# First layer of a GNN kernel: one-hots in pairs, a row's turn and gate product at other places of the step, bias inside the product with W

## The chip, the cores and the metric

One core of a Trainium2 chip runs the whole program in one launch. The metric is the device time in microseconds of one execution. Engines are named as in the profile: TensorE (PE), VectorE (DVE), ScalarE (ACT), GpSimd (POOL) and SyncE (SP), which starts most of the transfers.

## The reference

`x` is 6250 x 256 in float32, with 200000 edges (`src`, `dst`) sorted by `dst`. Two layers follow each other, each fed with a normalised `x` and added to it. In the first, `segment_sum` adds the rows `xt[src]` of a node's edges:

```python
def _L0_gnn_ref(x, W, b, edge_index):
    src, tgt = (edge_index[0], edge_index[1])
    xt = jnp.einsum('ni,oi->no', x, W) + b
    out = jax.ops.segment_sum(xt[src], tgt, num_segments=num_nodes)
    deg = jax.ops.segment_sum(jnp.ones_like(tgt, dtype=x.dtype), tgt, num_segments=num_nodes)
    out = out / (deg + 1.0)[:, None]
    return out
...
x = x + _L0_gnn_ref(_layernorm(x, axis=-1), L0_gnn_W, L0_gnn_b, edge_index)
x = x + _L0_ffn_ref(_layernorm(x, axis=-1)[None], ...)[0]
```

The second layer computes gate scores (16 a node, `x @ W_gat`), sends them through a graph attention over 131072 further edges, takes the best two of four experts for each node, and adds the two experts' outputs (256 to 512, GELU, 512 to 256) with softmax weights. The bias `b` is not zero here.

## The kernel before, in words

**Stages.** Nodes lie in 49 tiles of 128 (the last one shorter). The stages are: the prelude (0 to about 187 us: `x` is normalised and multiplied by W, tables of the edges are built), the edge loop of the first layer (about 202 to 1068), a passage to the second layer, the attention (1145 to 2242), and the experts (2242 to the end). The change touches the first two.

**Prelude.** The 49 tiles go through in seven blocks of seven. For each, TensorE turns the normalised rows (`turn_row`, L892) and multiplies them by W in two products (`through_W`, L895 to L901). ScalarE and VectorE split the result into a high and a low fp16 part (`XR`; ScalarE's `high` at L714, VectorE at L1192), with a scale from the largest entry of W (`wsc`). The bias isn't in this product. VectorE prepares the edges' indices ahead (L1111 is its first operation that needs them).

**Edge loop.** A step handles one tile of 128 destination nodes; it gathers by multiplying. For the tile's edges, the one-hot of the destination within the tile (`Sl`, 128 wide) and the one-hot of a part of the source (`OHC`, 98 wide) are multiplied into a matrix of counts C (sources by destinations), and C times `XR` gives the sums. One step has 16 rounds k (SCN). In round k:
- VectorE (`one_hots`, L1320 to L1326) writes Sl (L1323) and OHC (L1325) for four chunks of 128 edges, into a ring of four buffers (RING). The last axis of both tiles counts the four chunks (CPS = 4), so the entries of one chunk lie 4 apart in memory: 8 bytes in fp16. `iota_four` and `iota_key` repeat each number four times to match.
- TensorE (`build`, L932 to L938) multiplies the four chunks (L937, Sl as moving or weight operand and OHC the other, 98 columns out), then ScalarE (`evacuate`, L729 to L732) copies the result from PSUM into C.
- TensorE then runs `dense` (L940 to L948): C of the step before times `XR`, three of the 49 source blocks a round and four in the last, two products each (L945 with 257 columns, L946 with 256).

49 tiles make 50 steps, since one tile takes two passes.

**Work that rides on the loop.** The tile that has been summed a step ago is finished in the same rounds, at places written out by hand. VectorE: `add_sums` at k 4 (L1331), `degrees` 5, `means` 6 (L1340, L1341), `add_mean` 7, `add_bias` 8 (L1349, adds bias x degree / (degree + 1)), moments 9 and 10, `look` 11 and 12, `normalise` 13 (L1371, L1372). ScalarE: `deviation` at k 9, `keep_xT` (L744) at 12, `keep_h` (L749, the gate scores `hst`) at 15. TensorE: `turn_xn` (L960, turns the finished normalised row tile) at k 11, `turn_edges(q + 1)` (L954, turns the next tile's edges, waits for their fetch) at 12, `h_product` (L967, rows times W_gat) at 14. Each engine works in its program's order; semaphores tie them.

**GpSimd** has one queue. In step q it runs `fetch(q)` (L631 to L637: waits until the edges before are turned, makes row indices, starts an indirect DMA of the edges into `eb`) and then `keep(q)` (L620 to L629: copies xT into AG at L626 and L627, waits for `hst_ready`, copies `hst` into H at L629). At the head of each step stand register loads for the loop's bounds and L647. `hst_ready` starts at 1, so `keep(q)` waits for the `keep_h` of step q - 1.

SP (L541 on) loads and stores a tile of `x` for each step, released by VectorE's `xnew_ready` (k 9), and reads weights for `look` (released at k 12).

Of the kernel before, what the change touches and what calls it, by code (L numbers as in the profile page):

```python
# [95 lines left out]
def gnn_moe(nc, x, src, dst, W, b, W_gat, att_src, att_dst, b_gat, ln_g, ln_b, W1, b1, W2, b2, edges, out):  # L96
# [25 lines left out]
    FIN = 10  # L122
# [7 lines left out]
    with ExitStack() as ctx:  # L130
# [55 lines left out]
        OHC = sb("OHC", [P, RING, KW, CPS], F16, g1)  # L186
        Sl = sb("Sl", [P, RING, P, CPS], F16, g1)
        iota_four = sb("iota_four", [P, P, CPS], F16, g1)
        iota_key = sb("iota_key", [P, KW, CPS], F16, g1)
# [18 lines left out]
        ones_col = sb("ones_col", [P, CK], F32, g1)  # L208
        inv = sb("inv", [P, 1], F32, g1)
# [17 lines left out]
        xTs = Sl[:, :, :, :].rearrange("p a b c -> p (a b c)").bitcast(F32)[:, 0:2 * D].rearrange("p (k d) -> p k d", d=D)  # L227
# [264 lines left out]
        def _(sp):  # L492

            sp.dma_start(W_sb[:, :, :], W.rearrange("(a p) i -> p a i", p=P)).then_inc(w_in, 16)
            sp.wait_ge(pads_set, 2)
# [6 lines left out]
            for b_ in range(NT // BT):  # L502
# [12 lines left out]
                if b_ == 1:  # L515
# [3 lines left out]
                    sp.dma_start(b_bc[:, :], bcast(flat(b), D)).then_inc(small_loaded, 16)  # L519
# [73 lines left out]
        def _(pool):  # L593
# [8 lines left out]
            nc.gpsimd.iota(iota_key[:, :, :], [[1, NHB], [RADIX, WN], [0, CPS]], base=0, channel_multiplier=0, allow_small_or_imprecise_dtypes=True)  # L602
            nc.gpsimd.iota(iota_four[:, :, :], [[1, P], [0, CPS]], base=0, channel_multiplier=0, allow_small_or_imprecise_dtypes=True)
# [4 lines left out]
            nc.gpsimd.memset(ones_col[:, :], 1.0)  # L608
            nc.gpsimd.iota(iota_lo[:, :], [[1, LO]], base=0, channel_multiplier=0,
# [7 lines left out]

            keeps = Chain(pool, keep_steps)

            def keep(n):  # L620
# [7 lines left out]
                pool.wait_ge(hst_ready, n + 1)  # L628
# [66 lines left out]
        def _(act):  # L695
# [44 lines left out]
            def keep_xT(n):  # L740
                act.wait_ge(xn_turned, n + 2)
                act.wait_ge(kept, n + 1)
                act.wait_ge(h_done, n + 1)
                nc.scalar.copy(xT[:, :, :].rearrange("p a n -> p (a n)"), PSF[:, XNT:XNT + D]).then_inc(xT_ready, 1)  # L744
# [9 lines left out]
            with act.Fori(0, half) as i:  # L754
                for h in range(2):
                    q = i * 2 + h
                    act.wait_ge(dense_done, q + 1)
                    for k in range(SCN):
                        evacuate(q, h, k)
                        if k == 9:  # L760
                            deviation(q)
                        if k == 12:
                            keep_xT(q)
                        if k == 15:
                            keep_h(q)
            Q = half * 2
            for n in range(2):
                deviation(Q + n)
                keep_xT(Q + n)
                keep_h(Q + n)  # L770
# [85 lines left out]
        def _(pe):  # L856
            pe.wait_ge(iotas_ready, 1)

            pe.wait_ge(w_in, 16)
# [35 lines left out]
            def through_W(t):  # L895
# [3 lines left out]
                for a in range(2):  # L899
                    last = nc.tensor.matmul(PS[:, 2 + t % 4, 0:D], xTs[:, t % 2, a * P:(a + 1) * P], WT[:, a, :], start=(a == 0), stop=(a == 1))  # L900
# [24 lines left out]
            pe.wait_ge(small_loaded, 16 * 7)  # L925
# [6 lines left out]
            def build(q, k):  # L932
# [3 lines left out]
                for w in range(CPS):  # L936
                    last = nc.tensor.matmul(PS[:, k % 2, w * KW:(w + 1) * KW], Sl[:, k % RING, :, w], OHC[:, k % RING, :, w], start=True, stop=True)  # L937
# [25 lines left out]
            def h_product(n):  # L963
                pe.wait_ge(xT_ready, n + 2)
# [7 lines left out]
            with pe.Fori(0, half) as i:  # L972
                for h in range(2):
                    q = i * 2 + h
                    for k in range(SCN):
                        build(q, k)
                        if k == 11:
                            turn_xn(q)
                        if k == 12:
                            turn_edges(q + 1)  # L980
                        if k == 14:
                            h_product(q)
# [6 lines left out]
            for n in range(2):  # L989
                turn_xn(Q + n)  # L990
                h_product(Q + n)
# [95 lines left out]
        def _(v):  # L1087
# [17 lines left out]
            v.wait_ge(w_in, 16)  # L1105
            vec.tensor_reduce(wsc[:, 0:1], W_sb[:, :, :], AX.XY, ALU.max, apply_absolute_value=True).then_inc(wmax_ready, 1)
# [195 lines left out]
            v.wait_ge(small_loaded, 16 * 7)  # L1302
# [17 lines left out]
            def one_hots(q, k):  # L1320

                v.wait_ge(built, q * SCN + (k + 1))
                vec.tensor_tensor(Sl[:, k % RING, :, :], iota_four[:, :, :],  # L1323
# [383 lines left out]
```

## Time and profile before

| | us |
|---|---|
| median of 3 runs (2816.93 to 2820.13) | 2818.79 |
| the profiled execution | 2817.6 |
| its span | 2815.6 |
| TensorE busy | 2444.0 (87%) |
| TensorE weight loads | 2079.2 (74%) |
| VectorE busy | 2186.7 (78%) |
| ScalarE busy | 1638.6 (58%) |
| GpSimd busy | 1061.1 (38%) |
| TensorE's mean granted clock | 0.959 of full |

The span runs from the first to the last instruction; the execution's time has 2.0 us around it. Busy shares are means over stages that are bound by different engines, so the argument goes by stage. In a row of the timeline the first number is the start in us, the second the duration in us, then engine, line, operation, output <- inputs and their shapes; "x4" behind it means that four instructions in a row are shown as one, and a bracket tells how long the engine was idle before and what ended it.

### The profile page before, as it was taken

The numbers are of one execution on the slowest core, as the hardware profiler recorded it, in microseconds if no ns is written. First come the engines' busy times: TensorE is split into PE (matmuls) and PEld (weight loads), VectorE is DVE, ScalarE is ACT, GpSimd is POOL, SyncE is SP. The second block draws the span as 40 slices with busy tenths as digits, with TensorE's granted clock in tenths as the row PEclk, the third lists the DMA queues.
The fourth block names the chain that finished last, engine by engine and source line by source line (L and its number), as shares of the span: only waits on it lengthen the run. The fifth ranks groups of instructions, "written<-read, shape, count | busy, mean of one in ns | idle before, by whom it ended". The sixth has DMA issues, their size and how long they took to land. (4 is left out here: it accounts for less than half of the span.)

```text
span 2815.6 us, 77445 instructions
## 1 busy us (share of the span) xinstructions
PE 2444.0 (87%) x26176; PEld 2079.2 (74%) x26176; DVE 2186.7 (78%) x6983; ACT 1638.6 (58%) x2261; POOL 1061.1 (38%) x1388
## 2 busy tenths in 40 slices
PE   3449999999999994788888888888888849999999
PEld 2339999999999994677777777777777726666666
DVE  6768888888888884888888888888888775555556
ACT  2224444444444443777777777777777745455555
POOL 0002222222222221777777777777777500000000
PEclk9769999999999997899999999999999979999999
DMA  4210000000000004121122121112111110000000
GB/s 132 102 49 19 23 24 25 24 23 23 23 23 23 23 23 130 32 36 32 35 35 35 32 36 35 33 35 36 31 36 35 22 68 15 7 15 15 7 15 17
DMA packets 112471, 97.62 MB, mean 35 GB/s; under 512 B 41851, under 2 KB 96027, under 8 KB 112315
## 3 DMA queue, kind: packets, MB, share of 16 engines
q1 hardware_dynamic: 83675, 85.14, 10.2%
q0 software_dynamic: 28768, 12.15, 4.7%
q8 instruction: 13, 0.21, 0.0%
q14 instruction: 15, 0.12, 0.0%
HBM read 79.84 MB, written 23.76 MB: 37 GB/s over the span
## 5 line engine op out<-in xcount | busy, mean ns | idle before, releaser
L684 POOL DMA_INDIRECT rows<-att_table,istage x848 | 845.5, 997 | 282.5 <-issue 282.2
L1013 PE MATMUL PS<-M,S 128*128 128x260 f16 x6784 | 791.6, 277 | 164.7 <-DVE M L1543 164.6
L1013 PEld LDWEIGHTS PS<-M,S 128*128 128x128 f16 x6784 | 657.9, 98 | 279.3 <-issue 172.7
L732 ACT CAST C<-PS 128x392 f16<-128x392 f32 x800 | 402.1, 503 | 471.6 <-PE PS L937 471.6
L945 PE MATMUL PS<-XR,C 128*128 128x257 f16 x2499 | 603.5, 278 | 0.0
L946 PE MATMUL PS<-XR,C 128*128 128x256 f16 x2499 | 590.0, 272 | 0.0
L784 ACT ACTIVATE ST<-lob,minus_node 128x1024 f16<-128x1024 f16 x432 | 460.0, 1135 | 4.2 <-DMA lob<-lo_rows 4.2
L937 PE MATMUL PS<-OHC,Sl 128*128 128x98 f16 x3200 | 420.7, 266 | 2.2 <-DVE OHC L1325 2.2
L789 ACT ACTIVATE ST<-ST 128x4096 f16<-128x4096 f16 x108 | 390.7, 3617 | 0.1
L1323 DVE TENSOR_TENSOR Sl<-iota_four,low 128x512 f16<-128x512 f16 x800 | 336.6, 421 | 36.7 <-DVE mv L1357 16.2
L937 PEld LDWEIGHTS PS<-OHC,Sl 128*128 128x128 f16 x3200 | 312.1, 115 | 13.4 <-issue 2.5
L1497 DVE TENSOR_SCALAR S<-iota_lo,estage 128x512 f16<-128x512 f16 x848 | 294.6, 358 | 0.0
L1325 DVE TENSOR_TENSOR OHC<-iota_key,key 128x392 f16<-128x392 f16 x800 | 284.1, 355 | 0.0
L1058 PE MATMUL PS<-AG,W1h 128*128 (+1 forms) x1248 | 265.9, 369 | 16.8 <-DVEq L1642 14.7
L945 PEld LDWEIGHTS PS<-XR,C 128*128 128x128 f16 x2499 | 259.4, 104 | 23.8
L946 PEld LDWEIGHTS PS<-XR,C 128*128 128x128 f16 x2499 | 254.5, 102 | 21.9
L844 ACT ACTIVATE hh<-PS,b1T,esc 128x512 f32<-128x512 f32 (+1 forms) x208 | 155.3, 752 | 191.4 <-PE PS L1058 182.5
L1070 PE MATMUL PS<-W2h,hh 128*128 128x256 f16 x2352 | 263.2, 273 | 1.5 <-DVE hh L1654 1.5
L1654 DVE SCALAR_TENSOR_TENSOR hh<-hh,esc 128x512 f16<-128x512 f32 (+1 forms) x208 | 145.3, 719 | 152.2 <-ACT hh L848 151.9
L1070 PEld LDWEIGHTS PS<-W2h,hh 128*128 128x128 f16 x2352 | 229.5, 98 | 36.7 <-issue 1.9
L1543 DVE TENSOR_TENSOR M<-vh,Hm 128x2080 f16<-128x2080 f16 x212 | 253.8, 1239 | 3.6
L1058 PEld LDWEIGHTS PS<-AG,W1h 128*128 128x128 f16 x1248 | 116.3, 96 | 152.4 <-issue 17.6
(309 smaller groups left out, 2398.9 us busy)
## 6 DMA issues: line engine op xcount, KB each, us to landing
lob<-lo_rows SPq DMA_DIRECT2D x108, 256.0 KB, 3.3
rows<-att_table,istage POOLq DMA_INDIRECT x848
xin<-x_pad SPq DMA_DIRECT2D x50, 128.0 KB, 2.1
x_next<-xnew SPq DMA_DIRECT2D x50, 128.0 KB, 1.8
XR<-x_next SPq DMA_DIRECT2D x7, 896.0 KB, 11.2
x_pad<-in_x_dram SPq DMA_DIRECT2D x1, 6250.0 KB
out_dram<-XR SPq DMA_DIRECT2D x12, 512.0 KB
W_see<-in_L_ffn_W_dram SPq DMA_DIRECT2D x100, 56.0 KB, 1.9
```

The lines of the kernel that those rows point to most:

```text
L684: pool.indirect_dma_start(rows[:, h, k, :], None, atable, bass.IndirectOffsetOnAxis(ap=istage[:, h * BC + k:h * BC + k + 1], axis=0)).then ...
L732: nc.scalar.copy(C[:, h, :, k * CPS * WN:(k + 1) * CPS * WN].rearrange("p a (w r) -> p w a r", r=WN), PS[:, k % 2, 0:CPS * KW].rearrange(" ...
L784: last = nc.scalar.activation(ST[:, h, j, :], lob[:, h, :], ACT.Abs, bias=minus_node[:, j:j + 1])
L789: nc.scalar.activation(flat_st, flat_st, ACT.Relu, bias=1.0, scale=-1.0).then_inc(turned_kept, 1)
L937: last = nc.tensor.matmul(PS[:, k % 2, w * KW:(w + 1) * KW], Sl[:, k % RING, :, w], OHC[:, k % RING, :, w], start=True, stop=True)
L945: nc.tensor.matmul(PS[:, PSY + h, 0:AGW], C[:, h, a, :], X16[:, a, D:2 * D + 1], start=(a == 0), stop=False, skip_group_check=True)
L946: last = nc.tensor.matmul(PS[:, PSY + h, 0:D], C[:, h, a, :], X16[:, a, 0:D], start=False, stop=(a == NHB - 1), skip_group_check=True)
L1013: last = nc.tensor.matmul(PS[:, j, 0:HIV], S[:, h, r, j * P:(j + 1) * P], M[:, h, r, part * HIV:(part + 1) * HIV], start=False, stop=False ...
L1058: last = nc.tensor.matmul(PS[:, c, 0:nt * P], W1h[:, wpart, a, e, c * P:(c + 1) * P], rhs, start=(a == 0 and wpart + xpart == 0), stop=(a ...
L1070: last = nc.tensor.matmul(o, hh[:, e % 2, hpart, c, t * P:(t + 1) * P], W2h[:, wpart, e, c, :], start=(c == 0 and hpart + wpart == 0), sto ...
L1323: vec.tensor_tensor(Sl[:, k % RING, :, :], iota_four[:, :, :], low16[:, k * CPS:(k + 1) * CPS].unsqueeze(1).to_broadcast([P, P, CPS]), ALU ...
L1497: return vec.tensor_scalar(S[:, h, r, :], iota_lo[:, :], estage[:, h, r:r + 1], None, ALU.is_equal)
```

## The change

The four chunks of a round are stored as two pairs, in each of which the entries of a chunk lie 2 apart (4 bytes), for both one-hots; the iotas shrink to pairs and are broadcast over them. `turn_xn` moves from k 11 to k 15, `h_product` from k 14 to k 4 of the step after, ScalarE's `deviation` from 9 to 10, `keep_xT` from 12 to 15, `keep_h` from 15 to 6, and the waits' counts are shifted to match: GpSimd's `keep(q)` waits for `hst_ready` of q + 2. The bias becomes a third product with one input row in `through_W` (a row of ones times b), so `add_bias` and one small product on VectorE go; `b` is loaded earlier, and enters into the scale `wsc`.

```diff
--- before
+++ after
...
-    FIN = 10
+    FIN = 9
...
-        OHC = sb("OHC", [P, RING, KW, CPS], F16, g1)
-        Sl = sb("Sl", [P, RING, P, CPS], F16, g1)
-        iota_four = sb("iota_four", [P, P, CPS], F16, g1)
-        iota_key = sb("iota_key", [P, KW, CPS], F16, g1)
+        OHC = sb("OHC", [P, RING, CPS // 2, KW, 2], F16, g1)
+        Sl = sb("Sl", [P, RING, CPS // 2, P, 2], F16, g1)
+        iota_two = sb("iota_two", [P, P, 2], F16, g1)
+        iota_key = sb("iota_key", [P, KW, 2], F16, g1)
...
+        ones_row = sb("ones_row", [1, P], F32, g1)
...
+            sp.dma_start(b_bc[:, :], bcast(flat(b), D)).then_inc(w_in, 16)
...
-                    sp.dma_start(b_bc[:, :], bcast(flat(b), D)).then_inc(small_loaded, 16)
...
-            nc.gpsimd.iota(iota_key[:, :, :], [[1, NHB], [RADIX, WN], [0, CPS]], base=0, channel_multiplier=0, allow_small_or_imprecise_dtypes=True)
-            nc.gpsimd.iota(iota_four[:, :, :], [[1, P], [0, CPS]], base=0, channel_multiplier=0, allow_small_or_imprecise_dtypes=True)
+            nc.gpsimd.iota(iota_key[:, :, :], [[1, NHB], [RADIX, WN], [0, 2]], base=0, channel_multiplier=0, allow_small_or_imprecise_dtypes=True)
+            nc.gpsimd.iota(iota_two[:, :, :], [[1, P], [0, 2]], base=0, channel_multiplier=0, allow_small_or_imprecise_dtypes=True)
...
+            nc.gpsimd.memset(ones_row[:, :], 1.0)
...
+            pool.sem_inc(kept, 1)
...
-                pool.wait_ge(hst_ready, n + 1)
+                pool.wait_ge(hst_ready, n + 2)
                 return nc.gpsimd.tensor_copy(H[:, ds(tile, 1), :].rearrange("p a n -> p (a n)"), hst[:, :])
...
-                act.wait_ge(kept, n + 1)
-                act.wait_ge(h_done, n + 1)
+                act.wait_ge(kept, n + 2)
+                act.wait_ge(h_done, n + 2)
                 nc.scalar.copy(xT[:, :, :].rearrange("p a n -> p (a n)"), PSF[:, XNT:XNT + D]).then_inc(xT_ready, 1)
...
                     for k in range(SCN):
                         evacuate(q, h, k)
-                        if k == 9:
+                        if k == 6:
+                            keep_h(q)
+                        if k == 10:
                             deviation(q)
-                        if k == 12:
+                        if k == 15:
                             keep_xT(q)
-                        if k == 15:
-                            keep_h(q)
             Q = half * 2
             for n in range(2):
+                keep_h(Q + n)
                 deviation(Q + n)
                 keep_xT(Q + n)
...
-            pe.wait_ge(w_in, 16)
+            pe.wait_ge(w_in, 32)
...
-                    last = nc.tensor.matmul(PS[:, 2 + t % 4, 0:D], xTs[:, t % 2, a * P:(a + 1) * P], WT[:, a, :], start=(a == 0), stop=(a == 1))
+                    nc.tensor.matmul(PS[:, 2 + t % 4, 0:D], xTs[:, t % 2, a * P:(a + 1) * P], WT[:, a, :], start=(a == 0), stop=False)
+                last = nc.tensor.matmul(PS[:, 2 + t % 4, 0:D], ones_row[0:1, :], b_bc[0:1, :], start=False, stop=True)
                 last.then_inc(xw_done, 1)
...
-                    last = nc.tensor.matmul(PS[:, k % 2, w * KW:(w + 1) * KW], Sl[:, k % RING, :, w], OHC[:, k % RING, :, w], start=True, stop=True)
+                    last = nc.tensor.matmul(PS[:, k % 2, w * KW:(w + 1) * KW], Sl[:, k % RING, w // 2, :, w % 2], OHC[:, k % RING, w // 2, :, w % 2], start=True, stop=True)
                 last.then_inc(built, 1)
...
-                pe.wait_ge(xT_ready, n + 2)
+                pe.wait_ge(xT_ready, n + 1)
                 pe.wait_ge(hst_ready, n + 1)
...
                         build(q, k)
-                        if k == 11:
-                            turn_xn(q)
+                        if k == 4:
+                            h_product(q)
                         if k == 12:
                             turn_edges(q + 1)
-                        if k == 14:
-                            h_product(q)
+                        if k == 15:
+                            turn_xn(q)
                         if k == 0:
...
+                h_product(Q + n)
                 turn_xn(Q + n)
-                h_product(Q + n)
+            h_product(Q + 2)
...
-            v.wait_ge(w_in, 16)
-            vec.tensor_reduce(wsc[:, 0:1], W_sb[:, :, :], AX.XY, ALU.max, apply_absolute_value=True).then_inc(wmax_ready, 1)
+            v.wait_ge(w_in, 32)
+            link(vec.tensor_reduce(wsc[:, 0:1], W_sb[:, :, :], AX.XY, ALU.max, apply_absolute_value=True),
+                 vec.tensor_reduce(wsc[:, 1:2], b_bc[:, :], AX.X, ALU.max, apply_absolute_value=True))
+            vec.scalar_tensor_tensor(wsc[:, 0:1], wsc[:, 1:2], 1.0 / D, wsc[:, 0:1], ALU.mult, ALU.max).then_inc(wmax_ready, 1)
...
-                vec.tensor_tensor(Sl[:, k % RING, :, :], iota_four[:, :, :],
-                                  low16[:, k * CPS:(k + 1) * CPS].unsqueeze(1).to_broadcast([P, P, CPS]), ALU.is_equal)
-                vec.tensor_tensor(OHC[:, k % RING, :, :], iota_key[:, :, :],
-                                  key16[:, k * CPS:(k + 1) * CPS].unsqueeze(1).to_broadcast([P, KW, CPS]), ALU.is_equal).then_inc(oh_ready, 1)
+                vec.tensor_tensor(Sl[:, k % RING, :, :, :], iota_two[:, :, :].unsqueeze(1).to_broadcast([P, CPS // 2, P, 2]),
+                                  low16[:, k * CPS:(k + 1) * CPS].rearrange("p (a b) -> p a b", b=2).unsqueeze(2).to_broadcast([P, CPS // 2, P, 2]), ALU.is_equal)
+                vec.tensor_tensor(OHC[:, k % RING, :, :, :], iota_key[:, :, :].unsqueeze(1).to_broadcast([P, CPS // 2, KW, 2]),
+                                  key16[:, k * CPS:(k + 1) * CPS].rearrange("p (a b) -> p a b", b=2).unsqueeze(2).to_broadcast([P, CPS // 2, KW, 2]), ALU.is_equal).then_inc(oh_ready, 1)
...
-                fin.link(vec.tensor_scalar(dgs[:, 2:3], dgs[:, 1:2], wsc[:, 3:4], None, ALU.mult),
-                         vec.tensor_tensor(dgs[:, 3:4], dgs[:, 1:2], acc_y[:, D:D + 1], ALU.mult))
+                fin.link(vec.tensor_scalar(dgs[:, 2:3], dgs[:, 1:2], wsc[:, 3:4], None, ALU.mult))
...
-            def add_bias():
-                fin.mark(vec.scalar_tensor_tensor(xnew[:, :], b_bc[:, :], dgs[:, 3:4], xnew[:, :], ALU.mult, ALU.add))
...
-                if k == 8:
-                    fin.catch()
-                    add_bias()
...
-            v.wait_ge(kept, Q + 3)
+            v.wait_ge(kept, Q + 4)
```

## Rows read from the trace of the kernel before

**Rows 1.** Windows, edge loop: window, length, busy us, clock, DMA share, GB/s

```profile
202.00:1068.00 866.00, 866.00 (x8447) 810.71 (x8446) 725.08 (x2691) 427.80 (x949) 199.40 (x495) 1.00 0.08 23
```

**Rows 2.** Timeline, TensorE, part of one step

```profile
614.03 0.29 PE L954 MATMUL PS<-identf,eb 128*128 128x128 f32 x1
...
614.82 0.53 PE L937 MATMUL PS<-OHC,Sl 128*128 128x98 f16 x4
...
615.84 0.53 PE L937 MATMUL PS<-OHC,Sl 128*128 128x98 f16 x4
...
617.25 0.53 PE L937 MATMUL PS<-OHC,Sl 128*128 128x98 f16 x4
617.60 0.29 PE L945 MATMUL PS<-XR,C 128*128 128x257 f16 x1
...
617.84 0.27 PE L945 MATMUL PS<-XR,C 128*128 128x257 f16 x1
```

**Rows 3.** Waits, 242 to 1040: waited for, us in total, times, longest

```profile
DVE fresh L1407 <- issue: 56.0, 46, 1.3
```

**Rows 4.** Timeline, TensorE, attention stage

```profile
1311.54 1.76 PE L1003 MATMUL PS<-Tad,ST 128*128 128x52 f16 x64
```

**Rows 5.** Timeline and window at the loop's start; columns as in rows 1

```profile
203.43 0.55 PE L937 MATMUL PS<-OHC,Sl 128*128 128x98 f16 x4
...
203.80 0.40 PE L945 MATMUL PS<-XR,C 128*128 128x257 f16 x1
...
203.00:205.00 2.00, 2.00 (x13) 1.55 (x12) 1.97 (x8) 0.51 (x1) 1.06 (x2) 0.50 0.00 0
```

**Rows 6.** Timeline, VectorE, round 8 of a step

```profile
607.15 0.48 DVE L1349 SCALAR_TENSOR_TENSOR xnew<-b_bc,dgs,xnew 128x256 f32<-128x256 f32 x1
607.54 0.42 DVE L1323 TENSOR_TENSOR Sl<-iota_four,low 128x512 f16<-128x512 f16 x1
```

**Rows 7.** Timeline, ScalarE's hst and GpSimd behind it

```profile
600.89 0.19 ACT L749 ACTIVATE hst<-PS 128x16 f32<-128x16 f32 x1
...
601.40 0.31 POOL L629 COPY H<-hst 128x16 f32 x1 [2.01 <-ACT hst L749]
...
604.31 0.46 POOL L647 COPY row_at<-jf 64x1 f32 x1 [1.96 <-issue]
...
606.30 1.20 POOL L637 DMA_INDIRECT eb<-edge_rows,row_idx  x1 [0.82 <-POOL row_idx L635]
```

**Rows 8.** DMA issues, 242 to 1040: count, us from issue to landing

```profile
eb<-edge_rows,row_idx POOLq DMA_INDIRECT x47, 2.7
```

**Rows 9.** Timeline of TensorE behind two gaps, and the windows after them

```profile
1283.58 0.61 PE L1013 MATMUL PS<-M,S 128*128 128x260 f16 x4 [3.94 <-DVE M L1543]
...
1462.12 1.06 PE L1013 MATMUL PS<-M,S 128*128 128x260 f16 x8 [1.81 <-DVE M L1543]
...
1284.50:1287.70 3.20, 3.20 (x17) 2.24 (x15) 2.61 (x9) 2.79 (x1) 2.44 (x3) 0.50 0.38 93
1462.50:1466.00 3.50, 3.50 (x34) 3.03 (x32) 3.16 (x11) 3.46 (x1) 2.59 (x4) 1.00 0.28 83
```

**Rows 10.** Timeline of TensorE in the prelude, and waits of 20 to 200

```profile
84.39 1.03 PE L900 MATMUL PS<-WT,Sl 128*128 128x256 f32 x4
85.26 0.38 PE L892 MATMUL PS<-identf,xs 128*128 128x128 f32 x2
...
DVE XR L1192 <- ACT XR L714: 30.7, 34, 2.9
```

**Rows 11.** Groups of instructions by line: count, busy us, mean ns, idle before

```profile
L1111 DVE TENSOR_SCALAR C<-C 121x1760 int32<-121x1760 int32 x1 | 1.1, 1077 | 8.6 <-DMA C<-in_src_dram 8.6
```

**Rows 12.** Groups by line again, VectorE's fp32 products and sums

```profile
L1331 DVE SCALAR_TENSOR_TENSOR acc_y<-acc_y,fresh,PS 128x257 f32<-128x257 f32 x52 | 24.7, 474 | 10.7 <-PE PS L946 10.7
L1442 DVE TENSOR_TENSOR A<-A,small 128x832 f32<-128x832 f32 x3 | 3.1, 1025 | 0.1
L1442 DVE TENSOR_TENSOR A<-A,m 128x832 f32<-128x832 f32 x2 | 2.0, 1024 | 0.1
```

More of the change, by code:

```diff
@@ L226, in gnn_moe @@
         xs = sb("xs", [P, BT, D], F32, g1)
-        xTs = Sl[:, :, :, :].rearrange("p a b c -> p (a b c)").bitcast(F32)[:, 0:2 * D].rearrange("p (k d) -> p k d", d=D)
+        xTs = Sl[:, :, :, :, :].rearrange("p a b c d -> p (a b c d)").bitcast(F32)[:, 0:2 * D].rearrange("p (k d) -> p k d", d=D)
         zrows = sb("zrows", [P, 2, D], F32, g1)
@@ L759, in _ @@
                         evacuate(q, h, k)
-                        if k == 9:
+                        if k == 6:
+                            keep_h(q)
+                        if k == 10:
                             deviation(q)
-                        if k == 12:
+                        if k == 15:
                             keep_xT(q)
-                        if k == 15:
-                            keep_h(q)
             Q = half * 2
             for n in range(2):
+                keep_h(Q + n)
                 deviation(Q + n)
                 keep_xT(Q + n)
-                keep_h(Q + n)
+            keep_h(Q + 2)
             act.wait_ge(nlev_ready, 1)
@@ L924, in _ @@
             pe.wait_ge(ones_set, 1)
-            pe.wait_ge(small_loaded, 16 * 7)
+            pe.wait_ge(small_loaded, 16 * 6)
             pe.wait_ge(idx_ready, 1)
@@ L1301, in _ @@
             v.sem_inc(loh_ready, 1)
-            v.wait_ge(small_loaded, 16 * 7)
+            v.wait_ge(small_loaded, 16 * 6)
             v.sem_inc(oh_ready, 1)
```

## The prediction

> **What bounds the kernel now.** I read the stages first [rows 1]: of 2815.6 us the graph layer's edge loop takes 866 us (202 to 1068). TensorE is busy in all of it at full clock, VectorE for 725 of the 866. GpSimd is idle for three quarters of the loop and ScalarE for half. There are 50 steps, so a step takes 17.3 us, and TensorE, which never pauses, sets it.
>
> The timeline of one step [rows 2] gives its cadence: builds (4 products) start 1.02 us apart (614.82, 615.84), with six dense products between. From a build's start to its first dense product it is 0.35 (617.25, 617.60), the first two dense products take 0.24, so the other four take 0.43: 0.108 each. A build costs 1.02 - 6 x 0.108 = 0.37, or 92 ns a product. The builds around the gate product stand 1.41 apart, so that costs 0.39. A step is 16 builds (5.9), 98 dense products (10.6), the gate product, and some 0.35 for the turns: 17.3. VectorE's own chain in the step is nearly as long; its loop head alone waits 1.3 us for nothing but register work ("issue") [rows 3], and its busy share is 84%.
>
> **The change, part by part.**
>
> *Interleave of two instead of four.* Builds read both operands with a step of 4 bytes instead of 8. The products of 52 columns at L1003, which read without a step, run 64 in 1.76 us, 27 ns each [rows 4]. The dense ones (256 columns, 108 ns) give 0.42 ns a column, so 98 columns without a step would take 41 to 52 ns by these two, and the builds take 92. At half clock, too, the next dense product starts 0.37 after a build [rows 5], hardly later than at full: the array does not limit builds, the strided reading does. The price at 4 bytes is shown nowhere: it lies between 44 ns (about full rate) and 92 (no gain); nothing speaks for less or more. If the time goes with the memory that a product passes over (784 bytes now, 392 then), it is 46 ns; if with the number of scattered elements, it stays 92. I take 46, a build of 0.18: elements alone are no limit, since dense reading takes 0.42 ns for each against 0.94 here, so it must be the distance. The Trainium skill's "SBUF — State Buffer" (Door 1: The DMA port swizzle, its note on cachelines) has it that two hits in a 16-byte line already give full bandwidth; today's builds have two, so by it the change gives them nothing (rival A, 2965). The trace disagrees with it in one half: with two hits the builds are not at full rate. TensorE alone would fall to 17.3 - 16 x 0.19 = 14.3 us a step.
>
> *VectorE.* L1323 and L1325 (421 and 355 ns) keep type and size, and both operands still have adjacent pairs; I price them unchanged. L1341 and L1349 go: L1349 with its 0.39 us in the queue (607.15 to 607.54) [rows 6], L1341 with a little (one column). VectorE's step falls to about 16.8. This pays only where VectorE bounds.
>
> *Row's turn at k 15, gate product at k 4 of the next step.* The work is the same on TensorE, but look at who waits. GpSimd's `keep` now waits for the hst that this step's `keep_h` writes at k 6 (it waited for the one written at k 15 of the step before). Behind `keep` in GpSimd's queue stand the loop's two register loads, L647, L635, and the indirect DMA L637 that fetches the next step's edges. `turn_edges(q+1)` stays at k 12 of this same step, and TensorE is in order: it stands still until that fetch has landed. Today the H copy starts 0.32 after hst ends (601.08 to 601.40), L637 starts 4.90 later (606.30) [rows 7], and it lands 2.7 after that [rows 8]; the turn at 614.03 has 5 us to spare. From hst's end to a turn it is 0.32 + 4.90 + 2.7 + 0.1 = 8.0 us, none of it waiting for an engine.
>
> So a loop closes in each step: edges turned (k 12) -> TensorE to build 6 of the next step -> hst -> GpSimd -> fetch -> turn. TensorE's part is 62 dense products (6.7), turns 0.35, gate product 0.39, nine builds: 7.5 + 9 x 0.37 = 10.8 today, 7.5 + 9 x 0.18 = 9.1 with faster builds. From build 6 to the end of hst: build 0.53, copy queue 0.42, hst 0.19, so 1.14 (0.95 with faster builds). Sum: 20.0 us with today's builds, 18.1 with faster ones, against 17.3. Two smaller moves: ScalarE's xT now comes at k 15, so GpSimd's L626 and L627 (1.5 us) run at the next step's start, done before hst. And `deviation` at k 10 gives std one build later, so VectorE may wait up to 1.02 us for it at k 13; its slack below covers that, and without the slack it would be VectorE's step. SP's three transfers keep their releases (k 9 and k 12).
>
> The faster TensorE is, the longer it stands: build 6 to k 12 takes 6 x 0.83 = 5.0 of the 9.0 that the fetch needs, so it is idle for some 3.8 us a step.
>
> *What that idle time does to the clock.* In the attention stage an idle gap of 3.94 us (to 1283.58) is followed by half clock (1.2 in place of 2.4 GHz) in the 3.2 us that follow, while gaps of 1.81 us leave it at full [rows 9]. If each step's gap does the same, TensorE loses half of 3.4 us, 1.7 us, inside the loop that closes: 19.8 us a step. The Trainium skill's "TensorE: Matmul & The Clock Gate" (HAM oscillation) warns of just this: bursts broken by waits fall back to half clock each time.
>
> *Bias through the product.* Each of 49 tiles gets a third product of 256 columns (its one input row saves no time in my sum): two instructions of 0.216 us at full clock (four take 0.86: 84.39 to 85.26), 0.43 a tile, twice that at half clock. Inside a block of seven tiles VectorE waits for TensorE's tile (L1192's idle, 30.7 us in 34 waits) [rows 10], so it isn't hidden; the blocks' other VectorE work hides the last tiles. Five tiles a block are awaited, two of them at half clock: 3 x 0.43 + 2 x 0.86 = 3.0, six blocks: +18 us (bounds 0 and 30, the end of a few gaps or a slower clock). Loading the bias first, the wsc maximum and the shorter iotas cost nothing: VectorE waits 8.6 us for the edges there anyway (L1111) [rows 11]; without that cover, 2 us.
>
> *Tail.* Two nodes without add_bias: -1 us; the extra h_product only moves.
>
> **Sum** for the forecast: 49 periods x (19.8 - 17.3 = 2.45) = 120, minus 2 for the last one (two passes of one tile skip the register loads), + 18 - 1: +135. The profiled execution is 2817.6 (span 2815.6), the median of the runs 1.2 above it: 2818.8 + 135 = 2954.
>
> **The rivals.**
>
> A (25%): the loop closes, builds stay at 92 ns. Step 20.0: 49 x 2.67 - 2 + 17 = +146, 2965. TensorE then idles some 2.6 us a step, between the gaps that kept and that lost the clock. For it: only the unknown width of a fetch.
>
> B (20%): builds faster, clock holds. Step 18.1: 49 x 0.77 - 2 + 17 = +53, 2872. For it: the gap is a little under the 3.94 that lost the clock; against it: every such gap at the end of a run of attention blocks did.
>
> C, the faster side (10%): the fetch comes in time and VectorE becomes the bound, 16.8 a step: -0.5 x 49 + 17 = -7, 2811. Its place is the path from hst to the landing: it decides once that path is under about 7.2 us rather than 8.0 (then the step is under today's 17.3), and with 6.8 VectorE takes over. [...] Against: nothing there waits for another engine.
>
> D (4%): VectorE's one-hots leave two elements a cycle. 512 and 392 elements at one each would cost some 0.55 us a pair more; fp32 at one per cycle is 474 ns for 257 elements and 1024 for 832 [rows 12], so 512 takes 0.72. Sixteen pairs: 25 us a step, about 3200 in all. The Trainium skill's "Vector Engine (DVE) Microarchitecture Reference" (§5.2) asks for runs of two adjacent 4-byte words, and the keys now repeat a single word. But a word repeated (L1442 with m) costs the same 1024 ns as one that isn't (with small) [rows 12].
>
> E (5%): gains and losses cancel within 0.2%, the bound of what the measurement can tell here.
>
> **How the numbers follow.** Forecast (builds faster, clock falls) 36%, A 25, B 20, C 10, D 4, E 5. The forecast's time is 2954; the clock may fall in only some steps, which fills the span to B. The range must hold forecast, A and B with the bias product's bounds (-18, +12) and the turn's: 2852 to 2995, leaving out C, D and E (19%). Faster by over 0.2%: most of C, 6%. Within: E and some of C, 8%. Slower: 86%.
>
> **What would show it.** L647 to L647 at 18 to 20 us; TensorE idle before L954, released by the DMA of eb, once a step, 2.6 to 3.8 us; GpSimd's order hst, H, L647, fetch unchanged at 4.9 us. Builds: 0.18 from a build's start to the dense product instead of 0.35. Granted clock in the loop near 0.9 instead of 1.00. First 187 us longer by some 18. The prediction is wrong if L954 doesn't wait (C), if L1323 grows (D), or if the loop's clock stays at 1.00 with builds at 0.18 (B).

## The result, and the profile after

The changed kernel takes 2960.76 us (median of 4 runs, 2949.03 to 2965.86) against 2818.53: a ratio of 1.0499, 95% interval 1.0465 to 1.0532. That is 142 us longer; forecast were 135. The total lies close, but by luck: two terms of the sum were wrong in opposite directions, and only the stages tell it. The profiled execution took 2949.03 us (span 2947.0), the fastest of the four, so the stages below add up to 131.4 us. The ratios below are of fast executions; one of the four with the bias alone took 4376 us at a granted clock of 0.73 and is left out.

**Where the time went.** Windows by stage, first of the kernel before, then of the changed kernel; columns as in [rows 1]. The cuts are GpSimd's first and last start of the row copy (L647, now L650) in the edge loop.

```profile
0.00:188.00 188.00, 80.37 (x374) 63.21 (x374) 131.58 (x439) 42.95 (x108) 8.44 (x23) 0.78 0.35 106
188.00:1019.50 831.50, 818.16 (x7974) 765.62 (x7975) 688.27 (x2558) 403.82 (x896) 192.71 (x480) 0.99 0.08 23
1019.50:2815.60 1796.10, 1545.44 (x17831) 1250.37 (x17828) 1366.89 (x3986) 1191.86 (x1258) 859.93 (x886) 0.96 0.16 33
```

```profile
0.00:252.00 252.00, 179.46 (x472) 104.39 (x472) 131.98 (x441) 46.71 (x108) 8.63 (x23) 1.00 0.26 79
252.00:1157.00 905.00, 745.11 (x8056) 660.59 (x8057) 685.63 (x2488) 407.97 (x905) 205.16 (x481) 0.95 0.07 21
1157.00:2947.00 1790.00, 1531.01 (x17752) 1235.83 (x17750) 1362.19 (x3953) 1188.05 (x1250) 862.48 (x886) 0.96 0.16 33
```

The prelude got 64 us longer (forecast 18), the loop 73.5 (forecast 118), the rest 6 shorter. In the loop TensorE is idle for 160 us (13 before); in the prelude it is busy for 179 us in place of 80, with only 98 instructions more. Of the loop's 73.5 us, 9 lie in the first two distances between row copies (25.2 and 19.7 us, before 14.2 and 21.6) and 64 in the 46 that follow. Of the 6 us that the rest got shorter, nearly all lie between the last row copy and the attention (99.3 us before, 92.7 now).

**The loop.** One step in the timeline of TensorE in the changed kernel (answers to [rows 2]):

```profile
609.83 0.33 PE L959 MATMUL PS<-identf,eb 128*128 128x128 f32 x1 [3.09 <-DMA eb<-edge_rows,row_idx]
...
616.11 0.35 PE L942 MATMUL PS<-OHC,Sl 128*128 128x98 f16 x4
616.95 0.35 PE L942 MATMUL PS<-OHC,Sl 128*128 128x98 f16 x4
...
624.13 0.35 PE L942 MATMUL PS<-OHC,Sl 128*128 128x98 f16 x4
624.33 0.27 PE L950 MATMUL PS<-XR,C 128*128 128x257 f16 x1
...
629.01 0.33 PE L959 MATMUL PS<-identf,eb 128*128 128x128 f32 x1 [2.85 <-DMA eb<-edge_rows,row_idx]
```

A build's first dense product starts 0.20 after it (0.35 before), builds stand 0.84 apart (1.02 before): a build costs 0.19 (I had taken 0.18). And the turn of the edges waits for the fetch, each step, some 3 us (waits, 290 to 1020: waited for, us in total, times, longest):

```profile
PE PS L959 <- DMA eb<-edge_rows,row_idx: 120.6, 39, 3.5
```

GpSimd's side of the same step, with ScalarE's hst ahead of it (answers to [rows 7]):

```profile
621.54 0.18 ACT L752 ACTIVATE hst<-PS 128x16 f32<-128x16 f32 x1
...
621.88 0.37 POOL L632 COPY H<-hst 128x16 f32 x1 [4.87 <-ACT hst L752]
...
624.62 0.21 POOL L650 COPY row_at<-jf 64x1 f32 x1 [1.95 <-issue]
...
626.36 1.03 POOL L640 DMA_INDIRECT eb<-edge_rows,row_idx  x1 [0.82 <-POOL row_idx L638]
```

From hst's end it is 0.16 to the H copy, 4.48 to the indirect DMA and 2.65 to the turn. So the loop closes as foreseen: turn 609.83, hst 621.54, fetch 626.36, turn 629.01.

**The clock in the loop.** Windows of the changed kernel around one spell of half clock:

```profile
592.00:609.50 17.50, 14.71 (x169) 13.29 (x169) 14.18 (x52) 8.56 (x19) 4.44 (x10) 1.00 0.07 23
611.20:614.20 3.00, 3.00 (x21) 2.30 (x20) 2.25 (x8) 1.00 (x2) 0.00 (x0) 0.52 0.00 0
614.50:629.00 14.50, 11.67 (x137) 10.50 (x134) 11.18 (x41) 7.38 (x17) 3.70 (x10) 1.00 0.10 28
```

The first window follows a gap of 2.99 us (the turn at 592.03) and has full clock; it ends in the gap of 3.09 us before the turn at 609.83, and behind that comes half clock (1.2 GHz). Of the last 46 steps 24 run at full clock all through, 17.6 to 18.1 us each; 22 hold half clock and take 19.2 to 21.1. The mean is 18.70, against 17.31 before.

**The prelude.** Timeline of TensorE in the changed kernel, one tile (answers to [rows 10]) and, at the loop's start, dense products:

```profile
122.66 1.91 PE L904 MATMUL PS<-WT,Sl 128*128 128x256 f32 x4
124.50 1.22 PE L905 MATMUL PS<-b_bc,ones_row 1*128 1x256 f32 x2
125.64 0.32 PE L888 MATMUL PS<-identf,pcol 49*1 49x49 f32 x2
...
267.03 0.42 PE L951 MATMUL PS<-XR,C 128*128 128x256 f16 x1
267.24 0.42 PE L950 MATMUL PS<-XR,C 128*128 128x257 f16 x1
```

And the window around the latter (clock in the third column from the end):

```profile
262.00:269.00 7.00, 2.96 (x18) 2.17 (x19) 4.26 (x16) 0.83 (x2) 1.68 (x5) 1.00 0.02 6
```

The four products with W take 1.84 us (122.66 to 124.50) where they took 0.87, so TensorE runs at half clock (1.2 GHz), and it does so in every tile: the mean of one is 636 ns over all 196. The product of one row takes 1.14 us for its two instructions, 0.57 each; an instruction with 128 rows and as many columns takes 0.46 beside it. The clock column says 1.00 for all of it and is wrong: at 267 us dense products still stand 0.21 apart, twice the 0.108 of full clock, under a 1.00. The first clock record of this execution starts at 269 us, where the distances become 0.11 (269.71, 269.82), and the column reads 1.00 for the time before it. Products' distances are what to read there.

### The profile page after: what moved, and what is told of

It reads as the page before. It is cut to its first block and busy times, and to the rows that moved or that the text cites. A ratio compares the mean times of both kernels' runs of the same rounds, so it can differ in the third digit from the quotient of the medians.

```text
span 2947.0 us, 77499 instructions
## 1 busy us (share of the span) xinstructions
PE 2455.6 (83%) x26278; PEld 2000.8 (68%) x26278; DVE 2179.8 (74%) x6881; ACT 1642.7 (56%) x2262; POOL 1076.3 (37%) x1389
## 5 line engine op out<-in xcount | busy, mean ns | idle before, releaser
L951 PE MATMUL PS<-XR,C 128*128 128x256 f16 x2499 | 618.1, 281 | 0.0
L950 PE MATMUL PS<-XR,C 128*128 128x257 f16 x2499 | 618.1, 282 | 0.0
L1331 DVE TENSOR_TENSOR Sl<-iota_two,low 128x512 f16<-128x512 f16 x800 | 341.5, 427 | 67.9 <-PE PS L942 40.9
L942 PE MATMUL PS<-OHC,Sl 128*128 128x98 f16 x3200 | 289.9, 214 | 2.2 <-DVE OHC L1333 2.2
L1333 DVE TENSOR_TENSOR OHC<-iota_key,key 128x392 f16<-128x392 f16 x800 | 291.0, 364 | 0.0
L950 PEld LDWEIGHTS PS<-XR,C 128*128 128x128 f16 x2499 | 255.5, 102 | 28.5
L951 PEld LDWEIGHTS PS<-XR,C 128*128 128x128 f16 x2499 | 249.5, 100 | 27.9
L942 PEld LDWEIGHTS PS<-OHC,Sl 128*128 128x128 f16 x3200 | 240.7, 101 | 27.6 <-issue 2.5
L1064 PEld LDWEIGHTS PS<-AG,W1h 128*128 128x128 f16 x1248 | 116.4, 96 | 152.7 <-issue 18.1
```

Of the source, the lines that this page charges most:

```text
L950: nc.tensor.matmul(PS[:, PSY + h, 0:AGW], C[:, h, a, :], X16[:, a, D:2 * D + 1], start=(a == 0), stop=False, skip_group_check=True)
L951: last = nc.tensor.matmul(PS[:, PSY + h, 0:D], C[:, h, a, :], X16[:, a, 0:D], start=False, stop=(a == NHB - 1), skip_group_check=True)
L1064: last = nc.tensor.matmul(PS[:, c, 0:nt * P], W1h[:, wpart, a, e, c * P:(c + 1) * P], rhs, start=(a == 0 and wpart + xpart == 0), stop=(a ...
L1331: vec.tensor_tensor(Sl[:, k % RING, :, :, :], iota_two[:, :, :].unsqueeze(1).to_broadcast([P, CPS // 2, P, 2]), low16[:, k * CPS:(k + 1) * ...
```

## Experiments

Times are medians; each run has the time of the kernel before beside it, between 2818.86 and 2819.17 us. "Step" is the mean distance of GpSimd's row copies in the loop, from the third copy on.

**Pairs alone.** The kernel before with the new tiles, iotas, `one_hots` and `build` and nothing else.

```diff
-                    ... Sl[:, k % RING, :, w], OHC[:, k % RING, :, w], ...
+                    ... Sl[:, k % RING, w // 2, :, w % 2], OHC[:, k % RING, w // 2, :, w % 2], ...
```

> Only the one-hots in pairs. In the changed kernel a build takes 0.19 us in place of 0.37. Theory 1: it does here too, TensorE alone would need 14.4 us a step, and VectorE's own chain takes over at once, between 16.8 and 17.3 us a step: 49 x (0 to -0.5), so 2794 to 2819 us, with gaps in TensorE of up to 2.9 us a step and perhaps half clock in some. Theory 2: VectorE's chain of 17.3 us was long only because it waited for TensorE's ring (4 buffers), and the step falls below 16.5 us: under 2780 us. Theory 3: pairs cost VectorE time (L1323 grows) and the step gets longer than 17.3.

Measured: 2805.83 us, ratio 0.9952 (0.9938 to 0.9965). Builds cost 0.19, L1323 and L1325 keep their time, the step is 17.05 us and TensorE waits at its row turn (waits, 290 to 1020):

```profile
PE PS L960 <- DVEq L1373: 66.5, 43, 1.8
```

Theory 1: VectorE takes over. Halving the build's price pays 0.25 us of 2.9 a step.

**Which operand.** Only Sl in pairs (the weights), and only OHC in pairs (the moving operand).

```diff
-                    ... Sl[:, k % RING, :, w], OHC[:, k % RING, :, w], ...
+                    ... Sl[:, k % RING, w // 2, :, w % 2], OHC[:, k % RING, :, w], ...
```

> Only Sl (the weights of the build, 128 columns) in pairs, OHC (the moving operand, 98 columns) stays at four. Read from the trace: a product of a build takes 92 ns before and 47 in the changed kernel. Theory 1 (the moving operand's distance limits it): 92 ns here, step 17.3 us. Theory 2 (the weight load's distance limits it): 47 ns here and the step of the run with pairs alone, 17.05. Theory 3 (both do, by their bytes): between, 60 to 80 ns.

```diff
-                    ... Sl[:, k % RING, :, w], OHC[:, k % RING, :, w], ...
+                    ... Sl[:, k % RING, :, w], OHC[:, k % RING, w // 2, :, w % 2], ...
```

> Only OHC (the moving operand, 98 columns) in pairs, Sl stays at four. Theory 1 (the moving operand limits): 47 ns a product, step 17.05 us. Theory 2 (the weight load limits): 92 ns, step 17.3 us. Theory 3 (both): between, 60 to 80 ns.

Measured, one execution each: 2816.29 and 2806.17 us. Builds in the timelines, first with Sl in pairs, then with OHC in pairs:

```profile
600.75 0.52 PE L937 MATMUL PS<-OHC,Sl 128*128 128x98 f16 x4
601.09 0.29 PE L945 MATMUL PS<-XR,C 128*128 128x257 f16 x1
```

```profile
601.34 0.36 PE L937 MATMUL PS<-OHC,Sl 128*128 128x98 f16 x4
601.54 0.27 PE L945 MATMUL PS<-XR,C 128*128 128x257 f16 x1
```

0.34 against 0.20 from the build to the dense product: between these two, the moving operand's distance alone sets the price (90 ns a product against 48), the weights' distance costs nothing.

**No interleave.** Each chunk's one-hot in one run.

```diff
+                vec.tensor_tensor(Sl[:, k % RING, :, :], iota_one[:, :].unsqueeze(1).to_broadcast([P, CPS, P]),
+                                  low16[:, k * CPS:(k + 1) * CPS].unsqueeze(2).to_broadcast([P, CPS, P]), ALU.is_equal)
```

> No interleave at all: each chunk's one-hot lies in one run, so the key operand repeats one word along the innermost axis and TensorE reads without a step. Theory 1 (fp16 one-hots need adjacent pairs of different elements in both operands to run at two or more elements a cycle): L1323 goes from 421 to 720 ns or more and L1325 from 355 to 600, a pair costs 0.55 us more, and VectorE's step becomes some 25.5 us: about 3215 us. Theory 2 (only the last axis being dense in the output and one operand matters): both keep 421 and 355, the step is VectorE's 17.05, about 2806 us. In both a product of a build takes 40 to 47 ns: half the distance again gives nothing more if the array limits at 98 columns (rows of the dense product: 0.42 ns a column, 41 ns), or 25 to 30 if distance alone counted.

Measured, one execution: 3149.84 us, step 23.9. VectorE's groups from 410 to 1020:

```profile
L1323 DVE TENSOR_TENSOR Sl<-iota_one,low 128x512 f16<-128x512 f16 x408 | 291.7, 715 | 18.3 <-PE PS L937 8.4 <-DVE xnb L1372 6.0
```

L1325 takes 559 ns. Both lose their speed (421 and 355 before): 1.40 ns an element in place of 0.82, 0.50 us a pair, and the step grows by 6.8 us over pairs alone (the one-hots take 7.8 us more of it, while 0.9 us of idle time at its head goes). That is less than the 3215 us of theory 1, but its cause holds: an operand that repeats one fp16 number along the innermost axis slows VectorE. In the changed kernel the innermost run is two different numbers, a 4-byte word that repeats, and both keep their speed (427 and 364 ns). By the Trainium skill's "Vector Engine (DVE) Microarchitecture Reference" (§5.2, measured on 32-bit numbers) a port streams at full rate only in runs of at least two adjacent 4-byte words; the changed kernel's fp16 keys, with a run of one, show no loss. On TensorE a product takes 46 ns here: with no distance it is no faster than with pairs. So at 4 bytes nothing is left to gain by distance: 0.47 ns a column against 0.42 of the dense ones.

**Moves alone.** Places and waits as in the change, one-hots and bias as before.

```diff
-                pool.wait_ge(hst_ready, n + 1)
+                pool.wait_ge(hst_ready, n + 2)
...
-                        if k == 14:
+                        if k == 4:
                             h_product(q)
```

> Only the moved places (gate product k 4, keep_h k 6, turn k 15, deviation k 10, keep_xT k 15); builds as before at 0.37 us. Theory 1 (the loop over GpSimd's fetch closes): nine builds lie in that loop, and with 0.19 each it takes 17.6 us at full clock in the changed kernel, so here 17.6 + 9 x 0.18 + 0.18 = 19.4 us a step, TensorE waits at L954 some 2 us a step for the DMA of eb: 2818 + 49 x 2.1 = about 2921 us, and up to 2950 if the clock falls in every third step as it does in the changed kernel. Theory 2 (the fetch is in time once TensorE is slow): 17.3 us a step, 2818 us.

Measured: 2911.33 us, ratio 1.0335 (1.0319 to 1.0351), step 19.17. Waits of TensorE from 290 to 1020:

```profile
PE PS L956 <- DMA eb<-edge_rows,row_idx: 57.2, 38, 1.8
```

The loop closes with slow builds too: 19.0 us at full clock. My rival A had 20.0 for this. Its first two distances take 46.8 us (35.7 before), so the loop's longer start comes with the moves as well.

**Bias alone.** The product of one row, `add_bias` gone, `b` loaded first.

```diff
+                last = nc.tensor.matmul(PS[:, 2 + t % 4, 0:D], ones_row[0:1, :], b_bc[0:1, :], start=False, stop=True)
```

> Only the bias put inside the product with W (one row of ones times b), add_bias gone. Theory 1 (one-row products keep TensorE at half clock for the whole prelude): the edge loop starts some 64 us later, all products with W show some 630 ns instead of a mean of 457, and the edge loop stays at 17.3 us a step: about 2881 us. Theory 2 (two more instructions of 0.22 to 0.43 us a tile, as I had priced them): about 2836 us.

Measured: 2881.62 us, ratio 1.0224 (1.0205 to 1.0243). The loop starts 63 us later and keeps 17.31 us a step; products with W show the changed kernel's mean:

```profile
L902 PE MATMUL PS<-WT,Sl 128*128 128x256 f32 x196 | 94.1, 636 | 0.0
L903 PE MATMUL PS<-b_bc,ones_row 1*128 1x256 f32 x98 | 59.6, 710 | 0.0
```

So 63 of the 64 us that the prelude lost are the bias product's, whatever the rest of the change.

**Bias over 128 rows.** The changed kernel with the same sum made of 128 rows.

```diff
-        ones_row = sb("ones_row", [1, P], F32, g1)
+        ones_row = sb("ones_row", [P, P], F32, g1)
...
-            nc.gpsimd.memset(ones_row[:, :], 1.0)
+            nc.gpsimd.memset(ones_row[:, :], 1.0 / P)
...
-                last = ... ones_row[0:1, :], b_bc[0:1, :], ...
+                last = ... ones_row[:, :], b_bc[:, :], ...
```

> The changed kernel, with the bias product made over 128 rows (all of them b, weights 1/128) in place of one row. Theory 1 (a product of one row leaves TensorE at half clock, here for the whole prelude): with 128 rows the clock rises and falls in the prelude as in the kernel before, the edge loop starts 18 to 30 us later than before instead of 64: about 2915 to 2927 us. Theory 2 (any third product makes the prelude that much longer): the products with W stay at some 630 ns, the prelude is 60 to 75 us longer, about 2960 us.

Measured: 2904.67 us, 56 less than the changed kernel. The loop starts at 201 us in place of 252. Two tiles of the prelude in TensorE's timeline, and its groups by line:

```profile
105.68 1.03 PE L904 MATMUL PS<-WT,Sl 128*128 128x256 f32 x4
106.55 0.59 PE L905 MATMUL PS<-b_bc,ones_row 128*128 128x256 f32 x2
...
107.20 1.03 PE L904 MATMUL PS<-WT,Sl 128*128 128x256 f32 x4
```

```profile
L904 PE MATMUL PS<-WT,Sl 128*128 128x256 f32 x196 | 59.1, 431 | 0.0
L905 PE MATMUL PS<-b_bc,ones_row 128*128 128x256 f32 x98 | 32.4, 415 | 0.0
```

The same product over 128 rows lets the clock rise (0.87 us for the four products, as before). One row against 128 is what held TensorE at half clock through the prelude; 13 us is what the third product costs without that.

**Pairs and moves, bias as before.**

> The changed kernel without the bias inside the product (add_bias stays in VectorE's round 8). Theory 1 (the parts add up): the prelude is as before, the edge loop as in the changed kernel (17.6 us a step, 19.3 where the clock falls): 2961 - 64 = about 2897 us. Theory 2 (VectorE's 0.5 us a step matters in the closed loop as well): 2897 + up to 25, about 2920 us.

Measured: 2929.11 us, ratio 1.0387 (1.0371 to 1.0403), step 19.59: 32 us above theory 1 and 9 above theory 2, so the parts don't add up. From the H copy to the fetch GpSimd needs 5.2 us in the mean of the steps between 400 and 700, against 4.6 in the changed kernel and 4.3 with moves alone. The difference lies in its small operations. GpSimd's timeline, the step of this run where that way is longest, then one of the changed kernel:

```profile
542.19 0.35 POOL L630 COPY H<-hst 128x16 f32 x1 [5.02 <-ACT hst L750]
...
542.74 0.78 POOL L655 TENSOR_SCALAR row_at<-row_at 64x1 f32<-64x1 f32 x1
545.46 0.71 POOL L648 COPY row_at<-jf 64x1 f32 x1 [1.95 <-issue]
...
547.70 1.09 POOL L638 DMA_INDIRECT eb<-edge_rows,row_idx  x1 [0.81 <-POOL row_idx L636]
```

```profile
639.46 0.48 POOL L632 COPY H<-hst 128x16 f32 x1 [4.41 <-ACT hst L752]
...
640.14 0.23 POOL L657 TENSOR_SCALAR row_at<-row_at 64x1 f32<-64x1 f32 x1
642.32 0.19 POOL L650 COPY row_at<-jf 64x1 f32 x1 [1.96 <-issue]
...
644.04 1.19 POOL L640 DMA_INDIRECT eb<-edge_rows,row_idx  x1 [0.81 <-POOL row_idx L638]
```

H copy to fetch takes 5.51 against 4.58 here, and in the closed loop that lengthens the step and the gap; half clock comes in more steps (119 us of it between 290 and 1020, against 78). VectorE's one-hots lie beside the long ones in the timeline (one starts at 542.74, one at 545.44), but beside the short ones too (one starts at 640.20, one runs from 642.12). Why these operations are long here and short there is not shown.

**Two rounds earlier.** The run before with the gate product at k 2 and `keep_h` at k 4.

```diff
-                        if k == 6:
+                        if k == 4:
                             keep_h(q)
...
-                        if k == 4:
+                        if k == 2:
                             h_product(q)
```

> One-hots in pairs and the moves (bias as before), but the gate product at k 2 and keep_h at k 4, two rounds earlier than in the changed kernel; all else as in the run with pairs and moves (2929 us). Theory 1 (the closed loop edges -> build 6 -> hst -> GpSimd -> fetch -> turn sets the step): two rounds less, -1.7 us or more, take it under VectorE's chain: TensorE no longer waits at L954's place for the DMA of eb, the step is VectorE's 17.05 us as with pairs alone, about 2800 to 2815 us. Theory 2 (something else in the moves costs, such as deviation or the turn at k 15): 2880 to 2930 us.

Measured: 2827.66 us, ratio 1.0030 (1.0019 to 1.0041), step 17.53, clock 1.00 in the loop. 101 us came back from two rounds, and all of the half clock went, so the closed loop had set the step. But the step is still 0.5 us above VectorE's 17.05, and, against theory 1, TensorE still waits for the fetch in each step, 1.1 us (waits, 290 to 1020):

```profile
PE PS L956 <- DMA eb<-edge_rows,row_idx: 46.5, 41, 1.3
```

Two rows of VectorE and the GpSimd operations beside them:

```profile
431.31 0.56 DVE L1328 TENSOR_TENSOR OHC<-iota_key,key 128x392 f16<-128x392 f16 x1
...
432.12 0.86 DVE L1328 TENSOR_TENSOR OHC<-iota_key,key 128x392 f16<-128x392 f16 x1
```

```profile
430.97 0.68 POOL L627 CAST AG<-xT 128x256 f32 x1 [5.42 <-ACT xT L745]
...
432.10 0.67 POOL L628 TENSOR_TENSOR AG<-xT,AG 128x256 f32 x1 [0.19 <-POOL latch L627]
```

L1328 takes 0.36 elsewhere. With `keep_xT` at k 15 GpSimd copies xT while VectorE starts the next step's one-hots, and these take up to 0.5 us longer. Between 410 and 1020 VectorE's OHC take 0.54 us a step more than with pairs alone, and its waits are nearly the same, so this is the 0.5 us; what the wait for the fetch would still cost without it, no run shows. With pairs alone no OHC of 570 was over 0.37, but some Sl took up to 0.90, also beside these copies. With `keep_xT` at k 13 (the last two runs below) the copies lie beside one-hots as well, and none was over 0.43. "SBUF — State Buffer" of the Trainium skill (Who interferes with whom) has a VectorE instruction with two SBUF inputs contend with a GpSimd instruction that reads SBUF; the 0.86 agrees, while the one-hots that stayed short beside the copies show that it does not cost time in each case.

**Pairs, bias over 128 rows, no moves.**

> Pairs, the bias inside the product with W over 128 rows, and no moves: add_bias is gone from VectorE, which sets the step with pairs alone (17.05 us). Theory 1 (VectorE's chain is the bound and is shortened by the 0.4 to 0.5 us of add_bias): 49 x -0.45 = -22 us in the loop, +13 us in the prelude as with 128 rows in the changed kernel, so 2806 - 9 = 2797 us. Theory 2 (shorter VectorE steps meet half clock in more of TensorE's gaps, or the wait at the turn): the loop gains nothing, 2819 us.

Measured: 2780.60 us, ratio 0.9866 (0.9851 to 0.9881), step 16.29 with the clock at 1.00. The loop gains 0.76 us a step on pairs alone, not 0.45: VectorE loses L1349 and L1341, and its waits for TensorE (with pairs alone 13.2 us in 36 steps, 0.37 a step) are gone, as is the half clock of pairs alone.

**The turn later**, at k 13 with `keep_xT`, the gate product at k 15; with bias over 128 rows, and with pairs alone.

```diff
-                        if k == 11:
+                        if k == 13:
                             turn_xn(q)
```

> As the run before (pairs, bias over 128 rows), with the row's turn at k 13 in place of 11, keep_xT at 13, gate product at 15; keep_h stays at k 15. Theory 1 (the 1.7 us that TensorE waits at its turn for VectorE's normalised row is what drops the clock in every second or third step, and those steps cost 0.2 us on average): the gap shrinks under 1 us, the clock stays at full, 16.4 us a step, some 5 to 9 us below the run before. Theory 2 (those gaps cost nothing, VectorE sets the step anyway): same as the run before, or longer if the later gate product delays GpSimd.

> Pairs alone (2806 us) with the row's turn at k 13, keep_xT at 13, gate product at 15, bias as before. Theory 1 (half clock in some steps costs 0.2 us a step): steps of 16.87 us at full clock, 2797 us. Theory 2: VectorE sets the step, 2806 us.

Measured: 2776.37 us (ratio 0.9855, 0.9841 to 0.9868) and 2792.30 us (0.9908, 0.9892 to 0.9923). On pairs alone the later turn is worth 13.5 us: windows from 290 on, pairs alone and then with the later turn:

```profile
290.00:1020.00 730.00, 660.44 (x7233) 577.05 (x7231) 622.86 (x2313) 368.32 (x813) 173.23 (x427) 0.96 0.08 24
```

```profile
290.00:1005.00 715.00, 647.75 (x7178) 545.45 (x7176) 609.76 (x2295) 369.06 (x807) 173.00 (x420) 1.00 0.09 24
```

The clock stays at full and the step falls from 17.05 to 16.85. TensorE still waits 1.5 us once a step, but for OHC at another round (waits, 410 to 1020):

```profile
PE PS L937 <- DVE OHC L1325: 53.7, 36, 1.5
```

Whether the gap's place or its being 0.3 us shorter kept the clock is not shown. With the bias gone from VectorE the clock was full already, and the later turn adds nothing that the intervals hold apart. 2776 us is the fastest version found; it beats both kernels.

## Why the prediction was right in its total and wrong in two terms

- **The closed loop** is right: L959 waits for the DMA of eb in every step, about 3 us (forecast 3.8, and 2.6 to 3.8 as its mark). At full clock a step takes 17.75, not 18.1: GpSimd's way from the H copy to the fetch is 4.6 us in the mean, not 4.90. The pause before the row copy stays at 1.95 us; the copy itself takes 0.21 in place of 0.44, and why is not shown. The run with moves alone and the two rounds earlier show the loop by itself.
- **Pairs** are right: 0.19 against 0.18 forecast. Rival A falls: two elements in 16 bytes were not at full rate (92 ns), four are (46 to 48). The Trainium skill's "SBUF — State Buffer" (Door 1, its note on cachelines) has two hits in a line suffice; for the moving operand the measurement differs, and it decides. My words for the cause, distance in both operands, were too wide: only the moving operand counts.
- **"If each step's gap does the same, TensorE loses 1.7 us"**: this step of the forecast failed. Half clock came in 22 of 46 steps, and cost 2 us in those; the granted clock in the loop was 0.95, not near 0.9. A step takes 18.70, between rival B's 18.1 and the forecast's 19.8. The 46 steps give +64 us, and the first two distances, which the sum had not apart, +9: +73.5 in all, in place of +118.
- **The bias product, +18**: this term was mis-sized by 46 us and failed by its mechanism: I priced two instructions at 0.22 or 0.43 us with the clock of the kernel before. A product of one row costs 0.57 an instruction, and it held TensorE at half clock for 49 tiles. My upper bound of 30 did not hold it. With 128 rows the price is 13 us, near the +18. The -44 of the loop and the +46 here cancel, and that made the total right.
- **VectorE's 16.8 without `add_bias`** was too high: 16.29 in the run with pairs and the bias over 128 rows. So rival C, had the fetch come in time, would by my estimate have been nearer 2785 than 2811 (49 times 1.0 us less, plus the 17). With `add_bias` the step is 17.05, and 16.85 where the clock held, so VectorE had 0.25 to 0.45 us of slack in the kernel before; I had read it as nearly none.
- **Rival D** did not come in the changed kernel, but its price was near right: 0.50 us a pair where the key repeats a single number (0.55 forecast).
- **The wait for std at k 13**: hardly any (12 us in 33 waits), covered.

So the profiled execution's +131.4 is the sum of +64 (prelude) and +73.5 (loop), less 6 after it. The other three executions are 9 to 17 us longer and have no profile, so where the rest of the median's +142 lies is open.

## What to carry to other kernels

Before moving a step, follow each queue behind the instruction whose wait changes, up to the engine that waits for its last result: here the new count on `hst_ready`, with the gate product at k 4, closed a loop of 17.75 us through TensorE, ScalarE, GpSimd and a DMA. Price an operand's stride for the moving operand first, and stop at pairs where the engine that writes the operand needs them. And a product whose rows fill little of the array is no cheap product: compare distances of equal products before and after, not the clock column alone.

## What the runs showed of the hardware

- A product of one row (fp32, 256 columns) takes 0.57 us an instruction where one of 128 rows takes 0.46 at half clock, and TensorE did not leave half clock in 200 us in which such a product stood in every tile. Why it is slower by itself stays open.
- The granted-clock column shows 1.00 until its first recorded change; here that hid the half clock of all products from the first with W (41 us) to 269 us.
- Moving operand, fp16, 98 columns: 92 ns at 8 bytes' distance, 47 at 4, 46 at 2. Weights: no effect of the same distances.
- At half clock a build's first dense product starts 0.33 us after it with pairs (268.10 and 268.43 in the changed kernel) and 0.37 at 8 bytes' distance [rows 5]: some 83 and 92 ns a product, so the distance still shows, a little.
- Whether TensorE's clock falls in a gap isn't told by its length: gaps of 3 us kept it in half of the steps of the changed kernel, gaps of 1.8 us lost it in 15 of 43 steps with pairs alone, and one of 1.56 us lost it with moves alone (the turn at 315.92), while 45 of 1.53 to 1.60 us kept it with pairs and the bias over 128 rows. What decides was not found.
- VectorE's one-hot of 355 ns took up to 864 ns beside GpSimd's fp32 copies, but not beside each of them. In both kernels and the nine runs with several executions, every one-hot over 450 ns between 290 and 980 lay beside such a copy.
